# Router logits from eight extra columns of the value and output projections, the output projection one turn later, and attention turns without a loop

**Trace summary.** One profiled execution on the slowest core, in us unless ns is written; L12 is line 12 of the kernel. 1 busy time (PEld: TensorE's weight loads), 2 busy tenths in 40 slices (PEclk: granted clock), 3 DMA queues, 4 the chain that ended last, 5 costly groups with the idle time before them and its releaser, 6 DMA issues.

```text
span 455.2 us, 11072 instructions
## 1 busy us (share of the span) xinstructions
PE 399.4 (88%) x2656; PEld 341.9 (75%) x2656; DVE 319.5 (70%) x1527; ACT 283.5 (62%) x761; POOL 248.2 (55%) x257
## 2 busy tenths in 40 slices
PE   3898989999999998766999999999899999999600
PEld 3677878888888887654888888888588888888500
DVE  4467888888888888963768665565388888887510
ACT  2767767777777776434555555555357888787620
POOL 4010455555555554444666666576115887787782
PEclk9999999999999999985999999999799999999955
DMA  7684111111111110130376545452633544442110
GB/s 264 219 308 130 49 49 47 47 47 47 47 47 47 47 47 26 43 91 30 108 196 189 140 140 140 116 149 97 199 96 94 156 129 134 134 135 69 42 47 6
DMA packets 40793, 47.16 MB, mean 104 GB/s; under 512 B 6499, under 2 KB 36070, under 8 KB 40496
## 3 DMA queue, kind: packets, MB, share of 16 engines
q1 hardware_dynamic: 33104, 28.80, 23.9%
q0 software_dynamic: 7648, 17.85, 11.1%
HBM read 26.18 MB, written 20.84 MB: 103 GB/s over the span
## 4 chain that ended last, share of the span: by engine, by line
PE 67%; DVE 14%; issue 5%; ACT 3%; POOL 3%; SPq 3%; DMA 1%; DVEq 0%; POOLq 0%; ACTq 0%
PE bank L1119 19%; PE bank L1267 11%; PE bank L1093 6%; PE bank L1258 6%; PE bank L1183 3%; PE bank L1226 3%; PE bank L1110 3%; PE bank L1173 3%; PE bank L1162 2%; PE bank L1219 2%; SPq L407 2%; DVE stats L707 2%; POOL out L505 1%; DVE idx L820 1%; PE bank L1207 1%
## 5 line engine op out<-in xcount | busy, mean ns | idle before, releaser
L621 ACT ACTIVATE silu_g<-bank 128x256 f32<-128x256 f32 x140 | 53.7, 383 | 68.3 <-PE bank L1119 68.2
L975 DVE TENSOR_TENSOR hidden<-silu_g,bank 128x256 f32<-128x256 f32 x140 | 58.8, 420 | 50.9 <-ACT silu_g L621 50.1
L456 POOL DMA_INDIRECT lower_rows<-rows_now x64 | 68.4, 1069 | 41.1 <-DVE rows_now L774 26.4
L1267 PE MATMUL bank<-w_s,hiddenT 128*128 x560 | 86.7, 278 | 0.2
L483 POOL DMA_INDIRECT upper_rows<-blk_in x70 | 67.3, 961 | 35.0 <-issue 29.3
L505 POOL DMA_INDIRECT out<-out_rows,to_token x70 | 69.3, 990 | 23.8 <-issue 15.7
L1267 PEld LDWEIGHTS bank<-w_s,hiddenT 128*128 128x128 f32 x560 | 73.9, 192 | 0.7 <-issue 0.5
L1119 PE MATMUL bank<-w_hi,blk_xT_hi 128*128 x140 | 68.4, 489 | 1.7 <-DVE blk_xT_lo L691 1.5
L465 POOL TENSOR_TENSOR rstd<-var_eps,minus_half 128x4 f32<-128x4 f32 x16 | 21.9, 1370 | 81.3 <-DVE var_eps L716 81.3
L1119 PE MATMUL bank<-w_hi,blk_xT_lo 128*128 x140 | 56.4, 403 | 0.0
L1258 PE MATMUL bank<-ident,hidden 128*128 128x128 f32 x280 | 54.6, 277 | 1.9 <-DVE hidden L975 1.7
(11 more groups left out here) (179 smaller groups left out, 889.6 us busy)
## 6 DMA issues: line engine op xcount, KB each, us to landing
blk_in<-upper_rows SPq DMA_DIRECT2D x70, 130.0 KB, 2.2
blk_in<-lower_rows SPq DMA_DIRECT2D x70, 66.0 KB, 2.3
x_in<-in_x SPq DMA_DIRECT2D x16, 256.0 KB, 2.8
x_all<-in_x SPq DMA_DIRECT2D x16, 256.0 KB, 5.4
w_s<-in_w SPq DMA_DIRECT2D x1, 2048.0 KB, 10.4
upper_rows<-fill_upper SPq DMA_DIRECT2D x13, 130.0 KB, 3.5
upper_rows<-blk_in POOLq DMA_INDIRECT x70, 2.9
out<-out_rows,to_token POOLq DMA_INDIRECT x70, 2.4
```

Source lines behind the costliest of these rows:

```text
L456: pool.indirect_dma_start(out=lower_rows[:, :], out_offset=bass.IndirectOffsetOnAxis(ap=rows_now[:, 1 - par, t, SLOT_NOW:SLOT_NOW + 1].bit ...
L621: nc.scalar.activation(silu_g[:, u % 2, :], B[u % 2][:, 0:INNER], ACT.Silu).then_inc(d_silu, 1)
L975: nc.vector.tensor_tensor(hidden[:, u % 2, :], silu_g[:, u % 2, :], B[u % 2][:, INNER:2 * INNER], ALU.mult).then_inc(d_mul, 1)
L1267: mm = nc.tensor.matmul(B[6 + u % 2][:, 0:DIM], hiddenT[:, u % 2, c * P:(c + 1) * P], w2_s[:, bass.ds(e, 1), c, :].rearrange("p a d -> p ( ...
```

**Starting point.**

- median of 3 runs: 459.56 us (459.2 to 460.42)
- profiled execution: 456.96 us, span 455.2 us
- busy TensorE / VectorE / ScalarE / GpSimd: 399.4 / 319.5 / 283.5 / 248.2 us
- chain that ended last: TensorE 67%, VectorE 14%, issue 5%, ScalarE 3%

**Task.**

```python
x = LayerNorm(x + linear_attention(x))     # 32 x 256 tokens, 128 wide, 16 heads of 8
#   q, k, v = x @ W.T + b;  q', k' = exp(proj(R) - |.|^2 / 2);  kv = k'^T v
#   out = (q' kv / (sum q' + 1e-8)) @ Wo.T + bo
logits = x @ router_w.T                    # 8 experts
# the best two experts, their softmax weights normalised to a sum of 1
y = sum over the two of w_e * (silu(x @ gate_e) * (x @ up_e)) @ down_e    # inner size 256
x = LayerNorm(x + y)
```

**Patch.** With resid = x + attn Wo + bo, the logits are rstd times (resid with its mean taken off) times the router's matrix. A matrix of centred router columns is folded into the value weights (which gives x's part of the logits) and into the output weights (the attention's part); the two projections are 136 columns wide. The biases of both go in as matmuls with a matrix of ones. Scaling by rstd is done on the gaps between the eight sorted logits. The output projection, which stood at the end of turn i-1's attention, stands in the next turn; the normalised rows are made one turn later; the loop of ten turns is written out; the rounding of the expert weights goes over eight turns in place of four.

```diff
 stage_a_turns:
-            straight(0, 4)
-            with eng.Fori(4, EARLY_GROUPS + 2, 2) as i:
-                turn(i, 0)
-                turn(i + 1, 1)
-            straight(EARLY_GROUPS + 2, GROUPS + 3)
+            straight(0, GROUPS + 3)
 TensorE, before the turns:
+            nc.tensor.matmul(B[6][:, 0:EXPERTS], center[:, :], router_s[:, :], start=True, stop=True)
+            nc.tensor.transpose(B[6][:, P:2 * P], woT_s[:, :], ident[:, :])
+            nc.tensor.transpose(B[6][:, 2 * P:3 * P], bo_s[:, :], ident[:, :]).then_inc(pe_fold, 1)
...
 TensorE, a turn:
+            def add_bias(half, which):
+                nc.tensor.matmul(half, ones_b[:, :], bias_split[:, which, :, :].rearrange("p t d -> p (t d)"),
+                                 start=True, stop=False, skip_group_check=True)
...
+                if live(c):
+                    pe.wait_ge(ac_attT, c + 1)
+                    if not first(c):
+                        pe.wait_ge(dv_place, c)
+                    for half in out_halves:
+                        add_bias(half, O_BIAS)
+                    for t in range(GT):
+                        mm = nc.tensor.matmul(out_halves[t // 2][:, (t % 2) * WIDE:(t % 2 + 1) * WIDE], attnT[:, t, :],
+                                              wo_ext[:, :], start=False, stop=(t % 2 == 1), skip_group_check=True)
+                    mm.then_inc(pe_wo, 1)
...
+                    for half in v_halves:
+                        add_bias(half, V_BIAS)
+                    for t in range(GT):
+                        mm = nc.tensor.matmul(v_halves[t // 2][:, (t % 2) * WIDE:(t % 2 + 1) * WIDE],
+                                              xT[:, par, t * P:(t + 1) * P], wv_ext[:, :],
+                                              start=False, stop=(t % 2 == 1), skip_group_check=True)
...
-                    for t in range(GT):
-                        mm = nc.tensor.transpose(B[6][:, t * P:(t + 1) * P], rows_now[:, par, t, 0:DIM], ident[:, :])
-                    mm.then_inc(pe_x2T, 1)
...
-                    for t in range(GT):
-                        mm = nc.tensor.matmul(B[7][:, t * EXPERTS:(t + 1) * EXPERTS], x2T[:, t, :], router_s[:, :],
-                                              start=True, stop=True)
-                    mm.then_inc(pe_logit, 1)
 ScalarE, a turn:
+                    for m, half in enumerate(v_halves):
+                        st = nc.scalar.activation(v_ext[:, par, 2 * m:2 * m + 2, :],
+                                                  half.rearrange("p (t d) -> p t d", t=2), ACT.Copy)
+                    st.then_inc(ac_v, 1)
...
-                    nc.scalar.activation(x2T[:, :, :], B[6][:, :].rearrange("p (t d) -> p t d", t=GT),
-                                         ACT.Copy).then_inc(ac_x2T, 1)
 VectorE, a turn (group d: norm; c: residual and logits):
-                    nc.vector.tensor_tensor(resid[:, :, :], B[5][:, :].rearrange("p (t d) -> p t d", t=GT),
-                                            x_all[:, bass.ds(c * GT, GT), :], ALU.add).then_inc(dv_res, 1)
+                    dve.wait_ge(pl_rstd, d + 1)
                     nc.vector.scalar_tensor_tensor(shift[:, :], meanvar[:, :, 0], -1.0, rstd[:, :],
                                                    ALU.mult, ALU.mult).then_inc(dv_shift, 1)
+                    dve.wait_ge(dv_gap, d + 1)
+                    nc.vector.tensor_tensor(gap8_norm[:, :, :], gap8[:, :, :], bc(rstd[:, :], 2, [P, GT, 8]),
+                                            ALU.mult).then_inc(dv_norm, 1)
...
+                    for m, part in enumerate(column_halves(0, DIM)):
+                        st = nc.vector.tensor_tensor(resid[:, par, 2 * m:2 * m + 2, :], part,
+                                                     x_all[:, c * GT + 2 * m:c * GT + 2 * m + 2, :], ALU.add)
+                    st.then_inc(dv_res, 1)
+                    for m, part in enumerate(column_halves(DIM, WIDE)):
+                        st = nc.vector.tensor_tensor(logit[:, 2 * m:2 * m + 2, :], part,
+                                                     v_ext[:, par, 2 * m:2 * m + 2, DIM:WIDE], ALU.add)
+                    st.then_inc(dv_logit, 1)
...
-                    nc.vector.tensor_tensor(v_tok[:, :, :], B[0][:, :].rearrange("p (t d) -> p t d", t=GT),
-                                            bc(bv_s[:, :], 1, [P, GT, DIM]), ALU.add).then_inc(dv_v, 1)
```

More of the change, by code:

```diff
@@ L57 @@
 ROW2 = ROW + DIM
+WIDE = DIM + EXPERTS
+V_BIAS, O_BIAS = range(2)
 VISITS = 2
@@ L140, in moe_kernel @@
         k_tok = sb("k_tok", [P, GT, DIM])
-        v_tok = sb("v_tok", [P, GT, DIM])
+        v_ext = sb("v_ext", [P, 2, GT, WIDE])
+        logit = sb("logit", [P, GT, EXPERTS])
         kv_den = sb("kv_den", [P, 2, DIM + HEADS])
@@ L461, in scatter @@
                         in_offset=None).then_inc(scattered[1 - par], 16)
-                if live(c):
-                    pool.wait_ge(dv_eps, c + 1)
+                if live(d):
+                    pool.wait_ge(dv_eps, d + 1)
+                    if not first(d):
+                        pool.wait_ge(ac_rows, d)
                     nc.gpsimd.tensor_tensor(rstd[:, :], var_eps[:, :], minus_half[:, :], ALU.pow).then_inc(pl_rstd, 1)
[L466 to L470, removed]
+                    pool.wait_ge(dv_slot, d + 1)
+                    pool.wait_ge(dv_pay, d + 1)
+                    pool.wait_ge(ac_rows, d + 1)
                     for t in range(GT):
@@ L568, in turn @@
                     round_x(1, 1)
[L569 to L573, removed]
+                if live(d):
+                    act.wait_ge(dv_norm, d + 1)
+                    nc.scalar.activation(exp8[:, :, :], gap8_norm[:, :, :], ACT.Exp).then_inc(ac_exp8, 1)
+                    if d >= 2:
+                        act.wait_ge(scattered[1 - par], (d // 2) * (16 * GT))
                     for t in range(GT):
-                        st = nc.scalar.activation(rows_now[:, par, t, 0:DIM], resid[:, t, :], ACT.Identity,
+                        st = nc.scalar.activation(rows_now[:, 1 - par, t, 0:DIM], resid[:, 1 - par, t, :], ACT.Identity,
                                                   bias=shift[:, t:t + 1], scale=rstd[:, t:t + 1])
@@ L597, in turn @@
                                          ACT.Copy).then_inc(ac_attT, 1)
[L598 to L601, removed]
+                if 0 <= i < EXPERTS:
                     act.wait_ge(w13_in, 16)
-                    round_weights(range(i * EXPERTS // 4, (i + 1) * EXPERTS // 4))
+                    round_weights([i])
             turn(-1, 1)
@@ L692, in xT_copy, with column_halves @@
                                         blk_xT_hi[:, u % 2, :].bitcast(F32), ALU.subtract).then_inc(d_xTc, 1)
+            def column_halves(lo, hi):
+                return [half.rearrange("p (t d) -> p t d", t=2)[:, :, lo:hi] for half in out_halves]
             def turn(i, par):
                 n, a, b, c, d = i + 1, i, i - 1, i - 2, i - 3
[L696 to L702, removed]
-                    nc.vector.tensor_tensor(resid[:, :, :], B[5][:, :].rearrange("p (t d) -> p t d", t=GT),
-                                            x_all[:, bass.ds(c * GT, GT), :], ALU.add).then_inc(dv_res, 1)
-                    dve.wait_ge(dv_res, c + 1)
+                if live(d):
+                    dve.wait_ge(dv_res, d + 1)
                     for t in range(GT):
-                        st = nc.vector.bn_stats(stats[:, t, :], resid[:, t, :])
+                        st = nc.vector.bn_stats(stats[:, t, :], resid[:, 1 - par, t, :])
                     st.then_inc(dv_stat, 1)
                     constants_stand(dve)
-                    dve.wait_ge(dv_stat, c + 1)
+                    dve.wait_ge(dv_stat, d + 1)
                     for t in range(GT):
@@ L737, in turn @@
[L737 to L753, removed]
@@ new lines, in turn @@
+                if live(c):
+                    dve.wait_ge(pe_wo, c + 1)
+                    if c < 3:
+                        dve.wait_ge(x_in_a, 16 * 3)
+                    else:
+                        dve.wait_ge(x_in_b, 16 * (GROUPS - 3))
+                    if c >= 2:
+                        dve.wait_ge(ac_rows, c - 1)
+                    for m, part in enumerate(column_halves(0, DIM)):
[6 more added lines that the diff above has]
+                    st.then_inc(dv_logit, 1)
@@ L764, in turn @@
+                if blocks_start(i):
+                    xT_copy(0, 0)
+                    xT_copy(1, 1)
                 if live(b):
@@ L770, in turn @@
                 if live(d):
+                    dve.wait_ge(ac_exp8, d + 1)
+                    nc.vector.tensor_reduce(sum8[:, :], exp8[:, :, :], AX_X, ALU.add).then_inc(dv_sum, 1)
+                    nc.vector.scalar_tensor_tensor(share[:, :], exp8[:, :, 1], -1.0, swapped[:, :],
+                                                   ALU.add, ALU.mult).then_inc(dv_share, 1)
+                    dve.wait_ge(dv_sum, d + 1)
```

(211 more changed lines are left out.)

128 lines of the change are left out of this document (43 added, 85 removed).

**Estimate beforehand.** TensorE was taken as the limit in the attention turns. From 459.6 us, 10.4 off for 16 turns, 2 added for folding and 3 off for slow turns gave 448.2; predicted 448 us, 440 to 456.

**After the run.** Change in run time: +1.1%.

The changed kernel takes 463.15 us (462.39 to 463.91, 6 runs) beside 459.21 us for the kernel before (457.21 to 460.42, 6 runs): a ratio of 1.0106, with a 95% interval of 1.0085 to 1.0128. The forecast was 448. The profiled execution has a span of 461.2 us, 6.0 more than before.

What follows compares the result with a forecast made beforehand.

Steps and rivals of the forecast that it cites:

- The step that failed: Attention turns: a turn of about 10.4 us in place of 11.05, 0.65 us saved, 16 times, 10.4 us in all.
- loses the addition of the value bias: VectorE, each turn: loses this addition, gains two logit additions, scaled gap and split residual, about as much; about 9.5 us work.
- TensorE's saving: Each attention turn: 0.47 us of transposes and 0.97 of router matmuls leave, 0.25 and 0.14 come; 1.05 us saved.
- the loop's jump: Loop of attention turns: the jump costs about 0.25 us a turn, seen as uneven turns of 11.30 and 10.79 us.
- The 0.65 us that the estimate held back for VectorE's waits: Attention turns: the part of the saving not expected to be seen, with VectorE waiting for GpSimd's 1.41 us power.
- The slower case that the prediction named: Attention turns: VectorE, waiting for power and exponentials, becomes a serial chain of about 11.3 us; about 466 us; slower 0.08.
- Folding the router into the weights: Start of the kernel: folding the router into the two weights lengthens it by an estimated 2 us.
- The two slow early turns: Turns at loop entry and while expert weights are rounded: should return about 3 us.

**Why the prediction was wrong.**

**The main cause.** The change moves the copy of the values out of their banks (output buffers of TensorE) from VectorE to ScalarE and puts it behind the exponential of q, which writes the new features of q. That exponential has to wait until the attention matmuls have read the old features, from turn 3 on for 0.8 to 1.9 us. TensorE's transposes of the next input need a bank which the copy empties, so that the exponential (0.69 us) and the copy (0.68 us) now stand between the attention matmuls and the transposes: TensorE waits 1.50 us in each of the turns 1 to 14, 21.9 us in all with the 0.87 of turn 0. The steady turn grew from 11.05 to 11.54 us. With the copy moved ahead of the exponential and nothing else, the kernel took 452.17 us (beside 457.93 for the kernel before) in place of 463.15 (beside 459.21), and turns 9 to 13 took 9.89 us. With the order left alone and a second buffer for the features of q, it took 451.46.

**The step that failed** was "I estimate a turn of about 10.4 us: 0.65 us saved, 16 times". It came from the sums of work on TensorE and VectorE. It counted that VectorE "loses the addition of the value bias", but put the copy that replaces it on ScalarE at nothing: it never asked what stands before the copy there and who waits for its end. ScalarE had idle time enough (14.96 us busy of 20), so its sum gave no warning. The order did: the old addition on VectorE started 0.04 us after the end of the value matmuls (93.27 and 93.31 in one turn), and TensorE's transposes did not wait for it in turns 1 to 13.

The Trainium skill's page "TensorE: Matmul & The Clock Gate", section "Architectural detail: the array is 16× 32×32, not 1× 128×128", states that ScalarE and VectorE take their instructions strictly in order. The trace agrees: in one turn the values stood ready at 118.56, and their copy ran at 120.22, behind the exponential that waited until 119.64.

**TensorE's saving was right.** Forecast were 1.05 us less matmul work a turn and 0.25 less for the loop's jump, thus 9.75 us of work on TensorE in place of 11.05. With the wait removed, a turn takes 9.89 us, of which TensorE is busy for 99% (34.63 of 35 us). The 0.65 us that the estimate held back for VectorE's waits was thus not needed in these turns, though VectorE has little left (31.99 of 35 us busy). Writing out the loop in the kernel before, alone, took 2.4 us off ten turns in the trace.

**The slower case that the prediction named was not the one that came.** It was a serial chain through GpSimd's power and the exponentials, 11.3 us a turn and 466 us in all; that these figures lie near the measured 11.5 and 463.15 is chance. With a multiplication of 0.19 us in place of the power, the steady turn stayed at 11.49 us. A relative of that chain does bind once the copy has been moved ahead: the turns in which the expert weights are rounded then still took 11.46 us, in a ring from TensorE through ScalarE's rounding, VectorE's subtraction of the rounded weights, the variance and the power (0.94 us of waiting for it) and back. With the copy ahead and the rounding put back into four turns, the kernel took 445.72 us. As the change stands, this cost is hidden behind the other wait: its turns take 11.54 us with the rounding and 11.50 without.

**The start and the ends of the attention part.** Folding the router into the weights cost 1.7 us, forecast 2. The two slow early turns, 3 and 4, were forecast to give back about 3 us beyond the saving of every turn. They took 23.13 us in place of 25.51, 2.4 less, although the new wait stands in them too; turns 0 to 4 together came out 1.3 us shorter. Not forecast at all: the rows are made one turn later, and in the last turns four scatters of GpSimd, the next power and the rows stand one behind the other before the first silu. From turn 14 to that silu the kernel takes 1.2 us more than before, and the multiplication in place of the power took 2.0 us off. That this order is the whole cause of the 1.2 us is not shown: the granted clock was at its lower level there (0.50), for a longer time than before.

**What to carry to other kernels.**

When work moves to an engine with idle time, look up the instruction that stands before it there and what that one waits for; then look who waits for the moved work. A copy that empties a bank belongs ahead of an operation that must wait for a buffer to be read. After such a wait is gone, look at each kind of turn by itself: here a ring through the rounding of the weights and the power set the turns with extra work, and TensorE was full in the others.

**Not expected of the hardware.**

The cost of a jump is seen in TensorE's pace: with the loop the turns alternate between 11.30 and 10.79 us, written out the turns 5 to 13 take 10.70 to 10.80 but for one, so the price lies almost wholly in the turn that follows the jump; in one such turn of the kernel before, VectorE stood for 0.48 us ahead of the residual without a wait that the trace shows. And an engine's idle time says little about a place in its order: ScalarE went from 15.68 to 14.96 us busy of 20 while it became the engine that TensorE waits for.
